# A selective scan followed by a quantised matrix multiplication on 8 cores: reordered scan steps with counted completions, and merged loads

### Which function is being tuned?

```python
# x: (4, 2048, 4096), 16 states per channel
def attn(x, A_log, D, x_proj_w, dt_proj_w, dt_proj_b):
    A = -jnp.exp(A_log)
    xp = jnp.einsum('bld,rd->blr', x, x_proj_w)
    dt_in, B, C = xp[..., :128], xp[..., 128:144], xp[..., 144:]
    dt = softplus(jnp.einsum('blr,dr->bld', dt_in, dt_proj_w) + dt_proj_b)
    dA = jnp.exp(dt[..., None] * A)
    dBx = dt[..., None] * B[:, :, None, :] * x[..., None]
    # over positions t:  h = dA_t * h + dBx_t;  y_t = sum_n h[:, n] * C_t[n]
    return y + D * x

def ffn(a, weight):     # both operands rounded to 8-bit integers, per row
    w_scale = max|weight| / 127;  w_q = round(weight / w_scale)
    a_scale = max|a| / 127;       x_q = round(a / a_scale)
    return ((x_q @ w_q.T) * a_scale * w_scale.T).astype(float16)

x = layernorm(x + attn(x, ...))
x = layernorm(x + ffn(x, weight))
```

### What was edited?

In both passes each quarter's VectorE steps are reordered: products with B of two states first, then their scans (or, in the first pass, their reductions), then the rest, so that dependent steps are mostly not neighbours. The drains between dependent steps are replaced by waits on `m_v`, and every step adds one to it (8 a quarter in the first pass, 12 in the second, before 4 and 4). In the second pass the wait for TensorE's last sums comes before the first product and no longer before the first product with C. ScalarE's wait, one below the last count, is left as it is. In the layernorm eight loads of y become one, and in the multiplication four loads of weight blocks become one, with the same bytes in the same 256-byte pieces.

```diff
@@ -569,24 +569,42 @@
                             v.wait_ge(m_s, C["s"])
                             if q0 == 0:
                                 v.wait_ge(m_ld, C["ld"])
-                            for k in range(NQ):
+                            ack = {}
+                            def emit(tag, wait_tags, fn):
+                                for w in wait_tags:
+                                    wv = ack.get(w) if isinstance(w, str) else w
+                                    if wv:
+                                        v.wait_ge(m_v, wv)
+                                i = fn()
+                                i.then_inc(m_v, 1)
+                                C["v"] += 1
+                                ack[tag] = C["v"]
+                            def B(k):
+                                n = q0 + k
+                                pb_ = o_dbx + (k % 2) * P
+                                return v.tensor_tensor(slab[:, pb_ : pb_ + P],
+                                                       slab[:, o_ut_ : o_ut_ + P],
+                                                       slab[:, o_br + n * P : o_br + (n + 1) * P],
+                                                       OP.mult)
+                            def ST(k):
                                 n = q0 + k
                                 pb_ = o_dbx + (k % 2) * P
                                 ph_ = o_h + (k % 2) * P
-                                if k >= 2:
-                                    v.wait_ge(m_v, C["v"] - (NQ - k))
-                                v.tensor_tensor(slab[:, pb_ : pb_ + P],
-                                                slab[:, o_ut_ : o_ut_ + P],
-                                                slab[:, o_br + n * P : o_br + (n + 1) * P],
-                                                OP.mult)
-                                v.drain()
-                                i = nc.vector.scalar_tensor_tensor(
+                                return nc.vector.scalar_tensor_tensor(
                                     slab[:, ph_ : ph_ + P], slab[:, pb_ : pb_ + P],
                                     1.0, slab[:, qb + k * P : qb + (k + 1) * P],
                                     OP.mult, OP.mult,
                                     accum_out=carry[:, dt * N + n : dt * N + n + 1])
-                                i.then_inc(m_v, 1)
-                                C["v"] += 1
+                            emit("B0", [C.get("pbx0", 0)], lambda: B(0))
+                            emit("B1", [C.get("pbx1", 0)], lambda: B(1))
+                            emit("S0", ["B0"], lambda: ST(0))
+                            emit("S1", ["B1"], lambda: ST(1))
+                            emit("B2", ["S0"], lambda: B(2))
+                            emit("B3", ["S1"], lambda: B(3))
+                            emit("S2", ["B2", "S0"], lambda: ST(2))
+                            emit("S3", ["B3", "S1"], lambda: ST(3))
+                            C["pbx0"] = ack["S2"]
+                            C["pbx1"] = ack["S3"]
                     else:
                         @blk.scalar
                         def _(s, dt=dt, q0=q0, qb=qb, o_dt_=o_dt_):
@@ -606,32 +624,55 @@
                             if q0 == 0:
                                 v.wait_ge(m_l[dt % 2], C["l%d" % (dt % 2)])
                                 v.wait_ge(m_ld, C["ld"])
-                            for k in range(NQ):
+                            ack = {}
+                            def emit(tag, wait_tags, fn):
+                                for w in wait_tags:
+                                    wv = ack.get(w) if isinstance(w, str) else w
+                                    if wv:
+                                        v.wait_ge(m_v, wv)
+                                i = fn()
+                                i.then_inc(m_v, 1)
+                                C["v"] += 1
+                                ack[tag] = C["v"]
+                            def B(k):
+                                n = q0 + k
+                                pb_ = o_dbx + (k % 2) * P
+                                return v.tensor_tensor(slab[:, pb_ : pb_ + P],
+                                                       slab[:, o_ut_ : o_ut_ + P],
+                                                       slab[:, o_br + n * P : o_br + (n + 1) * P],
+                                                       OP.mult)
+                            def TT_(k):
                                 n = q0 + k
                                 pb_ = o_dbx + (k % 2) * P
                                 ph_ = o_h + (k % 2) * P
-                                pg = o_g + k * L
-                                if k >= 2:
-                                    v.wait_ge(m_v, C["v"] - (NQ - k))
-                                v.tensor_tensor(slab[:, pb_ : pb_ + P],
-                                                slab[:, o_ut_ : o_ut_ + P],
-                                                slab[:, o_br + n * P : o_br + (n + 1) * P],
-                                                OP.mult)
-                                v.drain()
-                                nc.vector.tensor_tensor_scan(
+                                return nc.vector.tensor_tensor_scan(
                                     slab[:, ph_ : ph_ + P], slab[:, qb + k * P : qb + (k + 1) * P],
                                     slab[:, pb_ : pb_ + P],
                                     carry[:, dt * N + n : dt * N + n + 1],
                                     OP.mult, OP.add)
-                                v.drain()
-                                if k == 0:
-                                    v.wait_ge(m_t, C["t"])
-                                i = v.tensor_tensor(slab[:, pg : pg + L],
-                                                    slab[:, ph_ : ph_ + P],
-                                                    slab[:, o_cr + n * L : o_cr + (n + 1) * L],
-                                                    OP.mult)
-                                i.then_inc(m_v, 1)
-                                C["v"] += 1
+                            def CM(k):
+                                n = q0 + k
+                                ph_ = o_h + (k % 2) * P
+                                pg = o_g + k * L
+                                return v.tensor_tensor(slab[:, pg : pg + L],
+                                                       slab[:, ph_ : ph_ + P],
+                                                       slab[:, o_cr + n * L : o_cr + (n + 1) * L],
+                                                       OP.mult)
+                            v.wait_ge(m_t, C["t"])
+                            emit("B0", [C.get("pbx0", 0)], lambda: B(0))
+                            emit("B1", [C.get("pbx1", 0)], lambda: B(1))
+                            emit("T0", ["B0"], lambda: TT_(0))
+                            emit("T1", ["B1"], lambda: TT_(1))
+                            emit("C0", ["T0"], lambda: CM(0))
+                            emit("B2", ["T0"], lambda: B(2))
+                            emit("C1", ["T1"], lambda: CM(1))
+                            emit("B3", ["T1"], lambda: B(3))
+                            emit("T2", ["B2", "C0"], lambda: TT_(2))
+                            emit("T3", ["B3", "C1"], lambda: TT_(3))
+                            emit("C2", ["T2"], lambda: CM(2))
+                            emit("C3", ["T3"], lambda: CM(3))
+                            C["pbx0"] = ack["T2"]
+                            C["pbx1"] = ack["T3"]
                         @blk.tensor
                         def _(t, dt=dt, q0=q0):
                             t.wait_ge(m_v, C["v"])
@@ -697,13 +738,12 @@
                     def _(sy, tt=tt, g=g, GT=GT, ob=ob):
                         if (tt, g - 2) in yt_snap:
                             sy.wait_ge(m_t, yt_snap[(tt, g - 2)])
-                        for k in range(GT):
-                            dt = g * GT + k
-                            i = sy.dma_start(
-                                out=slab[:, ob + k * 128 : ob + (k + 1) * 128],
-                                in_=bass.AP(y_hbm.tensor, (dt * nTT + tt) * 128 * 128,
-                                            [[128, 128], [1, 128]]))
-                            inc(i, "l%d" % (g % 2), 16)
+                        dt0 = g * GT
+                        i = sy.dma_start(
+                            out=bass.AP(slab, ob, [[SLAB, 128], [128, GT], [1, 128]]),
+                            in_=bass.AP(y_hbm.tensor, (dt0 * nTT + tt) * 128 * 128,
+                                        [[128, 128], [nTT * 128 * 128, GT], [1, 128]]))
+                        inc(i, "l%d" % (g % 2), 16)
                         yld_snap[(tt, g)] = C["l%d" % (g % 2)]
                     @blk.tensor
                     def _(t, tt=tt, g=g, GT=GT, ob=ob):
@@ -819,14 +859,14 @@
                 def _(sy, jg=jg, o_wgb=o_wgb):
```

(14 more changed lines are left out.)

### Where does the old version spend its time?

The page is one execution under the profiler, slowest core; times in us unless marked ns, Lnnn a source line. Parts: engine busy times, 40 slices in busy tenths (PEclk is TensorE's granted clock), DMA queues, the critical chain, the costliest instruction groups (busy, mean ns, idle before and its releaser), DMA issues.

```text
span 9372.5 us, 26700 instructions; the slowest of 8 cores (9339.2 to 9372.5 us)
## 1 busy us (share of the span) xinstructions
PE 1441.8 (15%) x5664; PEld 577.9 (6%) x5664; DVE 3888.6 (41%) x4392; ACT 1521.2 (16%) x1258; POOL 0.2 (0%) x4
## 2 busy tenths in 40 slices
PE   1111011002410000000111111111111232112321
PEld 0000000000100000000000000000001111011110
DVE  1222222221014666666677777777774000240002
ACT  0000000000133333333222222222221000010000
POOL 0000000000000000000000000000000000000000
PEclk9999999999555555555555555555555666556665
DMA  2444444445652000000100000000002212322123
GB/s 52 73 67 72 76 67 69 71 75 88 151 156 72 11 11 11 11 11 21 34 14 14 14 14 14 14 14 14 14 22 92 51 43 50 105 93 51 43 51 102
DMA packets 856545, 474.77 MB, mean 51 GB/s; under 512 B 786432, under 2 KB 806912, under 8 KB 845856
## 3 DMA queue, kind: packets, MB, share of 16 engines
q1 hardware_dynamic: 856384, 473.05, 23.5%
HBM read 330.10 MB, written 142.75 MB: 50 GB/s over the span
## 4 chain that ended last, share of the span: by engine, by line
DVE 29%; DMA 19%; ACT 16%; SPq 14%; PE 10%; DVEq 7%; issue 5%; ACTq 0%
DVE slab L621 10%; SPq L825 9%; DMA fb<-W 6%; ACT slab L562 6%; ACT slab L599 6%; PE ps_big L837 5%; DMA fa<-x_all 4%; DVEq L582 3%; DVEq L620 3%; DVE slab L578 3%; DVE slab L629 2%; DVE slab L583 2%; DMA slab<-xT_st 2%; PE ps_tr L257 2%; DMA gd_st<-slab 2%
## 5 line engine op out<-in xcount | busy, mean ns | idle before, releaser
L621 DVE TENSOR_TENSOR_SCAN slab<-slab,carry 128x1024 bf16<-128x1024 bf16 x512 | 1203.3, 2350 | 38.4
L599 ACT ACTIVATE slab<-slab,A_sb 128x1024 bf16<-128x1024 bf16 x512 | 546.2, 1137 | 2030.2 <-DVE slab L629 1132.0
L562 ACT ACTIVATE slab<-fc,bias,A_sb 128x1024 bf16<-128x1024 f32 x512 | 593.8, 1230 | 953.4 <-DVE slab L583 582.0
L642 PE MATMUL py<-slab,ident_sb 128*128 128x512 bf16 x1024 | 450.4, 620 | 1805.7 <-DVE slab L629 1805.7
L852 DVE TENSOR_TENSOR fc<-ps_big,wsrep 128x512 f32<-128x512 f32 x64 | 39.7, 682 | 1502.0 <-PE ps_big L837 1502.0
L583 DVE SCALAR_TENSOR_TENSOR slab<-slab 128x1024 bf16<-128x1024 bf16 x512 | 627.4, 1225 | 40.0 <-issue 2.1
L837 PE MATMUL ps_big<-slab 128*128 128x512 bf16 x2048 | 473.7, 396 | 1064.4 <-DMA slab<-wq_st 1064.4
L616 DVE TENSOR_TENSOR slab<-slab 128x1024 bf16<-128x1024 bf16 x512 | 351.1, 686 | 465.5 <-ACT slab L599 465.5
L578 DVE TENSOR_TENSOR slab<-slab 128x1024 bf16<-128x1024 bf16 x512 | 352.3, 688 | 440.1 <-ACT slab L562 440.1
L234 ACT ACTIVATE wsrep<-fb,st 128x4096 f32<-128x4096 f32 x32 | 118.7, 3709 | 2096.6 <-DVE st L228 2096.6
L223 DVE TENSOR_REDUCE st<-fb 128x1 f32<-128x4096 f32 x32 | 141.4, 4420 | 697.2 <-DMA fb<-W 697.2
(11 more groups left out here) (86 smaller groups left out, 1387.0 us busy)
## 6 DMA issues: line engine op xcount, KB each, us to landing
fb<-W SPq DMA_DIRECT2D x32, 2048.0 KB, 16.3
slab<-wq_st SPq DMA_DIRECT2D x2048, 32.0 KB, 1.8
fa<-x_all SPq DMA_DIRECT2D x24, 2048.0 KB, 23.0
slab<-xT_st SPq DMA_DIRECT2D x96, 512.0 KB, 4.7
wq_st<-slab SPq DMA_DIRECT2D x32, 1024.0 KB, 15.7
xT_st<-slab SPq DMA_DIRECT2D x16, 1024.0 KB, 8.4
dt_st<-slab SPq DMA_DIRECT2D x32, 512.0 KB, 3.2
u_st<-slab SPq DMA_DIRECT2D x32, 512.0 KB, 4.4
```

What stands on the lines that cost most here:

```text
L562: i = s.activation(slab[:, qb + k * P : qb + (k + 1) * P], fc[:, 0:P], AF.Exp, scale=A_sb[:, dt * N + n : dt * N + n + 1], bias=bias16[:, ...
L599: i = s.activation(slab[:, qb + k * P : qb + (k + 1) * P], slab[:, o_dt_ : o_dt_ + P], AF.Exp, scale=A_sb[:, dt * N + n : dt * N + n + 1])
L621: nc.vector.tensor_tensor_scan(slab[:, ph_ : ph_ + P], slab[:, qb + k * P : qb + (k + 1) * P], slab[:, pb_ : pb_ + P], carry[:, dt * N + n ...
L642: i = t.matmul(py0[:, qq * QL : (qq + 1) * QL], ident[:], slab[:, pg + qq * QL : pg + (qq + 1) * QL], start=False, stop=(n == N - 1))
```

### How long did it take before?

| stretch, us | what runs | DVE busy | ACT busy | PE busy | DMA share |
|---|---|---|---|---|---|
| 3000 to 4440 | first scan pass | 973.14 | 557.38 | 0.00 | 0.04 |
| 4440 to 7200 | second scan pass (and the end of the first) | 1989.68 | 569.70 | 505.04 | 0.08 |
| 7200 to 9372 | layernorms and matrix multiplication | 269.80 | 113.01 | 516.16 | 0.24 to 0.27 |

### What was predicted before the run?

VectorE was taken to pace the second scan pass, and load issuing, then transfer, to limit the unoverlapped multiplication's loads. 9396 us + 175 (scan) - 480 (weight loads) - 40 (activations' loads) = 9051 us; predicted 9050 us, range 8910 to 9210 us.

### Did it help?

The kernel now needs 5.2% less time.

The changed kernel takes 8893.0 us (median of 10 runs, 8866.3 to 8936.5) against 9384.6 us of the kernel before in its own 10 runs: ratio 0.9475, 95% interval 0.9454 to 0.9497. The profiled execution has a span of 8907.9 us.

What follows compares the result with a forecast made beforehand.

Steps and rivals of the forecast that it cites:

- issuing was the limit: Matrix multiplication: SyncE's 128 load issues take 60.7 us a column group; 32 would take 15 us, leaving the transfer as limit.
- the transfer's rate: Matrix multiplication: 4 MB a group at 110 to 160 GB/s takes 26 to 38 us, saving 480 us over 16 groups.
- The scan's loss: Second scan pass: ScalarE starts later, VectorE waits about 4.0 us instead of 0.67 us; net 175 us slower.
- Removing the drains: Second scan pass: gives back about 0.14 us twice per state, 1.15 us a quarter.
- The first pass: First scan pass: ScalarE's later start and the saved drains were expected to cancel.
- Merging y's loads: Activations' loads: 256 issues cut to 32, giving perhaps 40 us.
- The strongest way to the other side: Multiplication: strided reads at some 70 GB/s keep groups near 60 us, scan's loss stands alone: about 9550 us; chance of slower 0.05.

### Why was the prediction right on the direction and the mechanisms, and 157 us too high?

**Main cause of the result.** Merging the multiplication's weight loads, 128 issues of 32 KB to 32 of 128 KB a column group, gives the gain. With this part alone the kernel took 8869 us against 9439 us, 570 us faster; with the scan's reordering alone it took 9589 us, 149 us slower. The whole change measured 492 us faster; the parts, with some 30 us for y's loads, add up to 451 us, and the 41 us between stay open. In this stage nothing overlaps: a group's loads are issued, TensorE waits for all of them, computes for 29.5 us, and only after the stores of the results are issued does the queue issue the next group's. TensorE's 16 waits fell from 1064.4 us to 458.8 us, 606 us, and this stage with the layernorms from 2357 to 1740 us. The prediction said that issuing was the limit and would give way to the transfer. That is right in the main, though issuing took 20.8 us a group and not the 15 us it had put: a 128 KB load's issue took 0.51 us in the median and some were held up for over 1 us.

**The term that was mis-sized.** The step that failed is the transfer's rate. The prediction put the transfer of 4 MB at 110 to 160 GB/s, 26 to 38 us, and so the saving at 30 us a group, 480 us in all. The transfer measured 24.2 us from first issue to TensorE's start (4 MB / 24.2 us = 173 GB/s), and the saving 37.9 us a group, 606 us. These 126 us are most of the miss. The rate had been read off the 512 KB loads, of which the median one lands in 4.7 us, latency included. The same profile had what was needed to take the latency out: a 32 KB load lands in 1.8 us, so 480 KB more took 2.9 us, 169 GB/s. Within a group the loads follow each other without a wait between them, so the rate without the latency is the one to try. That 169 and 173 GB/s are so close is one agreement of two medians from different stages; no run tests the method further. A second reading gives a bound: the old stretch moved 71 GB/s with the DMA engines 32% busy, so fully busy ones would move about 220 GB/s by this estimate, 19 us for 4 MB. The Trainium skill, DMA: Bandwidth & Descriptors, section on the anatomy of one DMA, puts a fixed cost of about 2.0 us on every DMA of the path it measured, mostly the wait for the write's receipt. That path is the one of DMAs issued from GpSimd, and SyncE issues the loads here; the 1.8 us in which the 32 KB loads land are near it.

**Was it still the issuing?** Hardly. The DMA engines, 32% busy in the old load stretch, are 80% busy in the new one. With 4 loads of 1 MB a group in place of 32 of 128 KB, TensorE's 16 waits fell only from 458.8 to 424.7 us, with the DMA engines up to 98% busy. That kernel also moved the weight in packets of 1 KB and not of 256 bytes, so it shows that the transfer limits it, but not how the last 34 us divide between issues and packets.

**The scan's loss.** The prediction said that ScalarE's wait, one below the last count, would now mean a much later step, that VectorE's wait would grow from 0.67 us to about 4.0 us in three of four quarters, and that it cost 175 us net. VectorE's idle time is 4.00 us, and the second pass grew from 79.2 to 84.2 us a tile, some 160 us over 32 tiles. With the scan's reordering alone the second pass grew by the same 149 us as the kernel (ratio 1.0144). Two small terms were off against each other. Removing the drains gave more than forecast: from first product to last end a quarter takes 13.88 us and not 15.34 us, 1.46 us less where 1.15 us were forecast. Against that, VectorE's idle time at a tile's start grew, by about 0.8 us a tile: its waits outside the 96 quarter boundaries sum up to 810.7 - 96 x 4.0 = 427 us, before 465.5 - 96 x 0.67 = 401 us. A tile: 3 x 3.33 - 4 x 1.46 + 0.8 = 5.0 us, as measured. Why the 0.8 us came stays open.

**What the prediction left out.** ScalarE's wait on the count, the gate that lets its exponentials start, is only one of two gates. The wait for TensorE's sums, moved ahead of the quarter's first product, holds VectorE nearly as long. With ScalarE's gate alone moved, to four below the last count, VectorE still idled 3.86 us, now for TensorE; with TensorE's wait alone put back it idled 3.93 us for ScalarE. Only with both moved did the idle time go: 8598 us against 9459 us, ratio 0.909, the second pass 377 us shorter. Leaving this out cost the forecast next to nothing, because the two gates end together, but whoever had mended ScalarE's wait alone on the strength of it would have found nothing.

**The rest.** The first pass was put at no change: 1465.5 and 1461.4 us. ScalarE's later start there is paid for by the removed drains: VectorE's waits for the exponentials grew from 440.1 to 521.6 us, 82 us, while its steps in a quarter shrank from 7.74 to 7.08 us, 84 us over 128 quarters. Merging y's loads was put at 40 us, from no row; kernels with and without it, nearly equal in the waits for weights but on different chips, differ by 27 to 34 us, and no run has it alone. The kernel before, 9395.8 us in its first three runs, was 9384.6 us in ten, which is another 11 us. The strongest way to the other side, strided reads at 70 GB/s, did not happen: that figure was the rate of the issuing, with the DMA engines 32% busy.

**The semaphores.** Counting every VectorE step added nothing that shows up between neighbours: a product follows a counted product 0.60 us after its start, as it did after a counted one before the change (0.61 us). The Trainium skill, VectorE: DVE Perf Modes, section on the DRAIN you can't avoid, says that a semaphore after each operation costs nothing extra. The trace does not contradict it, but both of these products follow a counted one, and in the scans of these kernels no step goes uncounted without a drain behind it, so there is nothing to compare with.

### What carries over to other kernels?

When many small loads are issued back to back, compare the issue time with the transfer time, and read the transfer rate as bytes over time between two load sizes, not as one load's size over its landing time (here it came out right on one pair of sizes). When an experiment merges loads, look at the packets too: here they changed size with the loads. A wait written as "last count less one" names a step, not an amount of work: when every step starts counting, find which step it names now. And if an engine idles at a boundary, list all its gates with the time at which each opens before moving one; with two that open together, moving either shows nothing.

### What did the runs show of the hardware that was not expected?

How long a load's issue holds SyncE's queue does not go by its size alone. A 32 KB load's issue took 0.43 us in the median and a 128 KB one's 0.51 us. In the kernel with 1 MB loads a group's first issue took 0.69 us and the three behind it 3.7 to 4.5 us in three groups read one by one, with the DMA engines 96 to 98% busy in these load stretches; in the preparation a 512 KB load's issue took 0.36 us in the median. This fits a queue that is held back once the engines are full.

Making loads larger paid until then: 32 to 128 KB took the stretch from 62.3 to 24.2 us, 128 KB to 1 MB only to about 22 us. The merge to 1 MB also turned 256-byte packets into packets of 1 KB, though the blocks in memory were the same 256 bytes; the merge from 32 to 128 KB did not.

With an explicit drain between a product and the scan after it, the scan started 0.76 us after the product (before the change); with a wait on an earlier count in its place it started 0.60 us after it (6018.69 - 6018.09 in the kernel with both gates moved).
